# Router scores made in the attention stage, and expert products split into f32r parts

**Profile.** How to read it: one execution, slowest core, us unless ns; L and a number is a source line. 1 busy time by engine, 2 the same in 40 slices (tenths; PEclk the granted TensorE clock), 3 DMA queues, 4 the chain that set the end, 5 groups by cost and what they waited for, 6 DMA issues and landing times. The chain is left out here.

```text
span 2298.4 us, 29243 instructions
## 1 busy us (share of the span) xinstructions
PE 1851.9 (81%) x10402; PEld 1237.6 (54%) x10402; DVE 1267.1 (55%) x2136; ACT 971.3 (42%) x2058; POOL 502.5 (22%) x475
## 2 busy tenths in 40 slices
PE   6837999999999148558747999999999467999990
PEld 3414555565554137435524555555554266888880
DVE  3547777766763485534465776766674253222225
ACT  2312766766667034333303666656566211111111
POOL 2330001001010167523310211313123202222220
PEclk9856999999999668888957999999999757999995
DMA  5886332332410423456793443433340235555544
GB/s 178 252 200 120 75 66 55 86 85 54 104 31 20 135 73 110 129 176 212 231 187 79 86 84 70 104 78 84 84 88 20 69 104 177 195 195 192 192 149 151
DMA packets 159363, 274.74 MB, mean 120 GB/s; under 512 B 18896, under 2 KB 97008, under 8 KB 159248
## 3 DMA queue, kind: packets, MB, share of 16 engines
q1 hardware_dynamic: 143328, 234.29, 38.0%
q0 software_dynamic: 10208, 30.94, 4.1%
q10 hardware_dynamic: 5712, 8.00, 1.7%
HBM read 180.62 MB, written 89.93 MB: 118 GB/s over the span
## 5 line engine op out<-in xcount | busy, mean ns | idle before, releaser
L779 ACT ACTIVATE at_probs<-at_bank 128x512 f32<-128x512 f32 (+3 forms) x1536 | 694.9, 493 | 473.6 <-PE at_bank L935 453.5
L824 DVE TENSOR_REDUCE at_mx<-at_bank 128x2 f32<-128x1024 f32 (+3 forms) x640 | 695.5, 1115 | 244.9 <-PE at_bank L895 152.4
L935 PE MATMUL at_bank<-at_qst,at_kst 128*128 128x512 f32 (+3 forms) x1536 | 528.0, 392 | 39.5 <-DMA at_qst<-at_sh 26.1
L895 PE MATMUL at_bank<-at_kst,at_qst 126*128 126x512 f32 (+3 forms) x1536 | 422.6, 374 | 89.3 <-DMA at_qst<-at_page 35.0
L935 PEld LDWEIGHTS at_bank<-at_qst,at_kst 128*128 128x128 f32 x1536 | 271.3, 190 | 316.2 <-ACT at_probs L779 254.0
L895 PEld LDWEIGHTS at_bank<-at_kst,at_qst 126*128 126x128 f32 x1536 | 265.7, 201 | 152.8 <-issue 66.3
L950 PE MATMUL at_bank<-at_probs,at_vaug 128*32 128x512 f32 (+3 forms) x3072 | 328.8, 500 | 0.7
L732 POOL TENSOR_SCALAR at_xr<-at_xr,at_mv,at_rstd 128x256 f32<-128x256 f32 x64 | 77.1, 1217 | 590.0 <-DVE at_rstd L812 590.0
L746 POOL TENSOR_SCALAR_AFFINE_SELECT at_probs<-at_probs 128x512 f32<-128x512 f32 x128 | 81.2, 634 | 499.8 <-ACT at_probs L779 499.8
L1760 PE MATMUL moe_bank<-moe_xsT,moe_w 128*128 128x256 f32 x736 | 164.8, 383 | 1.2 <-DVE moe_xsT L1670 1.2
L1542 ACT ACTIVATE moe_hid<-moe_bank,moe_small 128x256 f32<-128x256 f32 x92 | 38.5, 470 | 299.4 <-PE moe_bank L1760 299.4
(11 more groups left out here) (200 smaller groups left out, 1868.0 us busy)
## 6 DMA issues: line engine op xcount, KB each, us to landing
moe_w<-e_w1T SPq DMA_DIRECT2D x23, 1024.0 KB, 5.0
moe_w<-e_w2T SPq DMA_DIRECT2D x23, 1024.0 KB, 5.6
qk_parts<-pj_nat SPq DMA_DIRECT2D x64, 256.0 KB
v_parts<-pj_values SPq DMA_DIRECT2D x8, 2048.0 KB, 8.9
at_qst<-qk_parts SPq DMA_DIRECT2D x64, 256.0 KB
at_kst<-qk_parts SPq DMA_DIRECT2D x64, 256.0 KB
qk_parts<-pj_nat SPq DMA_DIRECT2D x32, 512.0 KB, 5.6
at_vaug<-v_parts SPq DMA_DIRECT2D x26, 512.0 KB, 6.5
```

The costliest lines, as they stand in the source:

```text
L779: nc.scalar.activation(probs[:, s % 3, j, off:], bank[:, e % 3, off:], ACT.Exp, scale=SCALE).then_inc(s_ex, 1)
L824: nc.vector.tensor_reduce(out=into, in_=src[:, :, 0:nj * w].rearrange("p b (n w) -> p b n w", n=nj), axis=AX.X, op=ALU.max).then_inc(s_rd, 1)
L895: ins = nc.tensor.matmul(dst[:, par, a * w:a * w + w], qst[G % NBUF][0:RMAX, j, qt * P:(qt + 1) * P], kst[G % NBUF][0:RMAX, j, c * BLK:c * ...
L935: nc.tensor.matmul(bank[:, e % 3, off:], kst[G % NBUF][:, j, kt * P:(kt + 1) * P], qst[G % NBUF][:, j, qb * BLK + off:(qb + 1) * BLK], sta ...
```

**Starting point.**

- median of 3 runs: 2295.39 us (2295.26 to 2300.92)
- the profiled execution's own time: 2299.98 us
- its span in the trace: 2298.4 us
- TensorE busy in the span: 1851.9 us (81%)
- GpSimd busy in the span: 502.5 us (22%)
- slot loop, 1960 to 2240 us: TensorE / VectorE / ScalarE / GpSimd busy: 280.00 / 67.04 / 34.80 / 74.89 us of 280
- slot loop: granted clock, DMA share, rate: 1.00, 0.56, 185 GB/s
- first attention, 300 to 500 us: TensorE / VectorE / ScalarE busy: 195.85 / 147.97 / 135.27 us of 200
- router score reductions in the mixture stage: 32 of 128x256 on VectorE, 11.3 us

**Reference program.**

```python
x = layernorm(x + attention0(x))            # 16 heads, pages of 64
scores = einsum('bsd,d->bs', x, w_router)   # mixture of depths
top_scores, top_idx = top_k(scores, 512)    # per batch of 1024 tokens
update = sigmoid(top_scores) * (gelu(x[top_idx] @ W1 + b1) @ W2 + b2)
x = layernorm(x + x.at[top_idx].add(update))
x = layernorm(x + attention1(x))
# experts: each token goes to one of 8
assign = argmax(x @ centroids.T); alpha = sigmoid(affinity of it)
h = relu(layernorm(x, ln_g[e], ln_b[e]) @ w1[e].T + b1[e])
ye = x + h @ w2[e].T + b2[e]
x = layernorm(x + alpha * ye + (1 - alpha) * x)
```

**Change tried.** Three things change. (1) The scores of batches 0 to 2 are computed in the first attention by VectorE, 34 steps into the next batch, and stored twice, by lane and as a row; the mixture stage loads both. (2) Each expert product is three f32r products, as in the mixture stage. The high parts (w1, w2, tokens, hidden) are copies on ScalarE, the low parts of w1, w2 and the tokens are subtractions on VectorE, and the low part of the hidden tile is four subtractions on GpSimd, in its loop between the gathers and the stores. The hidden tile and the token features have one buffer instead of two, the split weights have one. (3) The inversion of slots uses two tables instead of three.

```diff
 # attention, layer 0
+            scores_of = {step_at[12 * NG * b + 34]: b - 1 for b in range(1, NBATCH)} if layer == 0 else {}
+            def router_scores(b):
+                dve.wait_ge(s_w, 16 * NW)
+                dve.wait_ge(s_y, TT * (b + 1))
+                for t in range(TT):
+                    if TT * b + t:
+                        dve.wait_ge(s_sc, TT * b + t)
+                    nc.vector.tensor_tensor_reduce(out=prod[:, :], in0=xr[:, b % 2, t, :], in1=wr[:, :], scale=1.0, scalar=0.0,
+                                                   op0=ALU.mult, op1=ALU.add, accum_out=sc[:, b, t:t + 1]).then_inc(s_sc, 1)
...
+                if layer == 0 and b and g == 3:
+                    sp.wait_ge(s_sc, TT * b)
+                    sp.dma_start(score_own[b - 1], sc[:, b - 1, :]).then_inc(s_scd, 16)
+                    sp.dma_start(score_d[b - 1].rearrange("(n p) -> p n", p=P), sc[:, b - 1, :], allow_slow_non_contiguous=True).then_inc(s_scd, 16)
...
 # mixture_of_depths
             for b in range(3):
+                sp.dma_start(sc[:, b, :], score_own[b]).then_inc(s_scl[b], 16)
+                sp.dma_start(row[:, b, :], score_d[b].partition_broadcast(P)).then_inc(s_row[b], 16)
                 sp.dma_start(x[:, b, :, :], x_in[b].rearrange("(n p) d -> p n d", p=P)).then_inc(s_x[b], 16)
...
-            scores(0)
-            score_row(0)
-            scores(1)
-            score_row(1)
-            scores(2)
-            score_row(2)
             choose(0)
...
 # experts, gpsimd
                 if j + 2 < NSLOT:
                     pool.wait_ge(s_t, j + 1)
                     load_slots(j + 2)
-                pool.wait_ge(s_ys, j + 1)
+                for n in range(NPAIR):
+                    f = slice(2 * n, 2 * n + 2)
+                    pool.wait_ge(s_hh, NPAIR * j + n + 1)
+                    nc.gpsimd.tensor_tensor(out=hidp[:, 1, f, :], in0=hid[:, f, :], in1=hidp[:, 0, f, :].bitcast(F32), op=ALU.subtract).then_inc(s_hl, 1)
+                pool.wait_ge(s_ys, j + 2)
...
 # experts, scalar: after the relus
+                high_hidden(j, 1)
+                high_hidden(j, 2)
+                high_hidden(j, 3)
+                if following:
+                    high_first(j + 1, turn + i, 1 - i)
+                    act.wait_ge(s_xg, j + 2)
+                    nc.scalar.copy(xsTp[1 - i][:, 0, :, :], xsT[:, :, :]).then_inc(s_xh, 1)
+                    high_second(j + 1, turn + i, 1 - i)
...
 # experts, vector
+            def low_first(j, i):
+                dve.wait_ge(s_w1h, j + 1)
+                nc.vector.tensor_tensor(out=w1p[:, 1, :, :], in0=w1[i][:, :, :], in1=w1p[:, 0, :, :].bitcast(F32), op=ALU.subtract).then_inc(s_w1l, 1)
+                dve.wait_ge(s_xh, j + 1)
+                nc.vector.tensor_tensor(out=xsTp[i][:, 1, :, :], in0=xsT[:, :, :], in1=xsTp[i][:, 0, :, :].bitcast(F32), op=ALU.subtract).then_inc(s_xl, 1)
...
                 if following:
                     gain_shift(j + 1, turn + i, 1 - i)
+                    low_first(j + 1, 1 - i)
...
+                if following:
+                    low_second(j + 1, 1 - i)
...
 # experts, tensor
-                pe.wait_ge(s_w1[i], 16 * turn + 16)
-                pe.wait_ge(s_xg, j + 1)
+                pe.wait_ge(s_w1l, j + 1)
+                pe.wait_ge(s_xl, j + 1)
                 for f in range(FC):
                     for kc in range(DC):
-                        ins = nc.tensor.matmul(hidden_bank(f), w1[i][:, kc, f * P:(f + 1) * P], xsT[i][:, kc, :],
-                                               start=(kc == 0), stop=(kc == DC - 1))
+                        for pw, px in PARTS:
+                            ins = nc.tensor.matmul(hidden_bank(f), w1p[:, pw, kc, f * P:(f + 1) * P], xsTp[i][:, px, kc, :],
+                                                   start=(kc == 0 and (pw, px) == PARTS[0]), stop=(kc == DC - 1 and (pw, px) == PARTS[-1]))
...
+                for f in range(FC):
+                    if f % 2 == 0:
+                        pe.wait_ge(s_hl, NPAIR * j + NPAIR + f // 2 + 1)
+                    for n in range(SUB):
+                        for px, pw in PARTS:
+                            ins = nc.tensor.matmul(bank[:, 6 + n, 0:D], hidp[:, px, f, n * P:(n + 1) * P], w2p[:, pw, f, :],
+                                                   start=(f == 0 and (px, pw) == PARTS[0]), stop=(f == FC - 1 and (px, pw) == PARTS[-1]))
+                        if f == FC - 1:
+                            ins.then_inc(s_o, 1)
```

More of the change, by code:

```diff
@@ L573, with attention @@
 NSTEPS = 12 * NGALL
-def attention(nc, layer, W, x_in, x_out, qk_d, ln_d, v_d):
+def attention(nc, layer, W, x_in, x_out, qk_d, ln_d, v_d, score_d=None, score_own=None):
     with Stage(nc, f"at{layer}") as S:
@@ L587, in attention @@
         PVLAG = 1 if layer == 0 else 2
-        NW = 1 if layer == 0 else 2
+        NW = 2
         RMAX = P - 2
@@ L597, in attention @@
         if layer == 0:
+            wr = S.sb("wr", [P, D]); prod = S.sb("prod", [P, D]); sc = S.sb("sc", [P, NBATCH - 1, TT])
             pagef = S.sb("pagef", [32, T]); page = S.sb("page", [32, T], F32R)
@@ L624, in attention @@
         s_rs = S.sem("rstd_ready"); s_y = S.sem("result_ready"); s_out = S.sem("result_stored")
+        s_sc = S.sem("scores_of_router"); s_scd = S.sem("scores_of_router_stored")
         block = S.block()
@@ L711, in _ @@
                     sp.wait_ge(s_out, 16 * b)
+                    if layer == 0:
+                        sp.wait_ge(s_sc, TT * b)
                     load_tokens(sp, b + 1)
+                if layer == 0 and b and g == 3:
+                    sp.wait_ge(s_sc, TT * b)
+                    sp.dma_start(score_own[b - 1], sc[:, b - 1, :]).then_inc(s_scd, 16)
+                    sp.dma_start(score_d[b - 1].rearrange("(n p) -> p n", p=P), sc[:, b - 1, :], allow_slow_non_contiguous=True).then_inc(s_scd, 16)
             store(NBATCH - 1)
             sp.wait_ge(s_out, 16 * NBATCH)
+            if layer == 0:
+                sp.wait_ge(s_scd, 32 * (NBATCH - 1))
         @block.gpsimd
@@ L769, in _ @@
                 act.dma_start(bo[:, :], W["L1_bout"].partition_broadcast(P)).then_inc(s_w, 16)
+            else:
+                act.dma_start(wr[:, :], W["m_wr"].partition_broadcast(P)).then_inc(s_w, 16)
             load_tokens(act, 0)
@@ L818, in _ @@
                     reciprocal_deviation(turn_of[n])
+                if n in scores_of:
+                    router_scores(scores_of[n])
                 if job[0] == "max":
@@ L1007, in mixture_of_depths @@
         s_x = [S.sem(f"tokens_loaded{b}") for b in range(NBATCH)]
-        s_sc = S.sem("scores_ready"); s_sct = S.sem("scores_transposed"); s_scc = S.sem("score_row_copied")
+        s_sc = S.sem("scores_ready"); s_scl = [S.sem(f"scores_loaded{b}") for b in range(3)]; s_sct = S.sem("scores_transposed"); s_scc = S.sem("score_row_copied")
         s_scd = [S.sem(f"score_row_stored{b}") for b in range(NBATCH)]; s_row = [S.sem(f"score_row_loaded{b}") for b in range(NBATCH)]
@@ L1124, in sigmoid @@
             def sigmoid(b):
-                act.wait_ge(s_sc, TT * b + TT)
+                if b < 3:
+                    act.wait_ge(s_scl[b], 16)
+                else:
+                    act.wait_ge(s_sc, TT)
                 nc.scalar.activation(sig[:, b, :], sc[:, b, :], ACT.Sigmoid).then_inc(s_sig, 1)
@@ L1171, in scores @@
                 for t in range(TT):
-                    if TT * b + t >= 2:
-                        dve.wait_ge(s_sc, TT * b + t - 1)
+                    if t >= 2:
+                        dve.wait_ge(s_sc, t - 1)
                     nc.vector.tensor_tensor_reduce(out=prod[:, t % 2, :], in0=x[:, b, t, :], in1=wr[:, :], scale=1.0, scalar=0.0,
@@ L1177, in score_row @@
             def score_row(b):
-                dve.wait_ge(s_sct, b + 1)
+                dve.wait_ge(s_sct, 1)
                 nc.vector.tensor_copy(scT[:, b, :], bank[0:TT, 4, 0:P]).then_inc(s_scc, 1)
@@ L1200, in choose @@
                 dve.wait_ge(s_row[b], 16)
+                if b < 3:
+                    dve.wait_ge(s_scl[b], 16)
                 for t in range(TT):
@@ L1331, in _ @@
             pe.wait_ge(s_ident, 16)
-            for b in range(3):
-                transpose_scores(b)
-            pe.wait_ge(s_scc, 3)
             transpose_chosen(0)
@@ L1353, in _ @@
                     if b == 1:
-                        pe.wait_ge(s_scc, NBATCH)
+                        pe.wait_ge(s_scc, 1)
                     transpose_chosen(b + 1)
@@ L1393, in experts @@
         xs = [S.sb(f"xs{i}", [P, SUB, D]) for i in range(2)]
-        xsT = [S.sb(f"xsT{i}", [P, DC, TS]) for i in range(2)]
-        hid = [S.sb(f"hid{i}", [P, FC, TS]) for i in range(2)]
+        xsT = S.sb("xsT", [P, DC, TS]); xsTp = [S.sb(f"xsTp{i}", [P, 2, DC, TS], F32R) for i in range(2)]
+        hid = S.sb("hid", [P, FC, TS]); hidp = S.sb("hidp", [P, 2, FC, TS], F32R)
```

(72 more changed lines are left out.)

20 lines of the change are left out of this document (9 added, 11 removed).

**Predicted.** The prediction took one ring through GpSimd's in-order work to bound each experts slot at 18.0 us; 2295 - 12 (mixture) + 3 (attention) + 3 (first splits) + 86 (slots) = 2375 us, range 2335 to 2415.

**Effect.** Run time went up by 6.9%.

The changed kernel took 2456.05 us (median of 4 runs, 2451.32 to 2462.82) against 2297.22 us (2295.26 to 2300.92): a ratio of 1.0692, 95% interval 1.0656 to 1.0727. The prediction was 2375 us with a range of 2335 to 2415: 80 us more than before, and it came to 159.

The account below looks back on a forecast made before the run.

Parts of the forecast that it names:

- The ring: Experts slot loop: addition, stores, landing, gathers, subtractions, products run in one chain; 17.6 us, 18.0 with hold-up, +86 us over 23 slots.
- addition, two stores, landing: Experts slot: 3.33 us from the addition's start to the end of the stores' issue, then 5.22 us landing.
- two gathers: Experts slot: GpSimd's two gathers after the landing take 2.26 us, as in the kernel before.
- four subtractions: Experts slot: GpSimd's four 128x512 subtractions of the hidden tile, 1.29 us each, make 5.2 us.
- The step that failed: Experts slot: the last pair's 12 split products on TensorE take 1.6 us.
- a fallen clock: Experts slot waits: a lower TensorE clock would lengthen the last products; no size given, so the range reaches further up.
- The step that was too small: Experts slot: VectorE's weight subtractions hold up GpSimd a little, taking the slot from 17.6 to 18.0 us.
- strongest case for a faster kernel: Experts slot: landing falls from 5.22 to about 2 us, ring about 14.3 us, kernel 2289 us; faster given 0.07.
- The mixture stage gave 4.6 us, not 12: Mixture stage: with scores and row loaded at once, first ranking starts after 6 us instead of 18.0; -12 us.
- The first attention cost 8.0 us, not 3: First attention: 24 reductions on VectorE with idle time; TensorE sets the pace and waits a little; +3 us.
- the splits ahead of the first slot: Experts stage before its first slot: the splits add 3 us.

**Why the prediction missed: right ring, two of its terms too small.**

**The main cause of the measured slowdown is GpSimd's order of work in the slot loop.** It subtracts the hidden tile's low parts, which the second products need, only after it has waited for the last slot's stores to land and issued two gathers. This joins addition of b2, stores, landing, gathers, subtractions and products into one ring of 21.13 us, where TensorE alone had set 14.25 us. The number that shows it: with the four subtractions moved ahead of that wait and nothing else changed, the kernel took 2293.4 us instead of 2456.1, and a slot 13.70 us. With the experts stage put back whole it took 2305.3 us.

**The ring was foretold, and held.** The prediction named the same chain, with 17.6 us by rows and 18.0 with a small allowance for VectorE holding GpSimd up; it made that +86 us over 23 slots, and the 22 from first to last addition cost +151. The last column is a slot of the kernel in which VectorE's weight subtractions were cut down and TensorE was kept busy through its wait, so that neither of the two costs below is in it:

| part of the ring | predicted us | one slot | the next slot | both costs removed |
|---|---|---|---|---|
| addition, two stores, landing | 8.55 | 8.62 | 8.23 | 8.41 |
| two gathers | 2.26 | 4.01 | 2.26 | 2.26 |
| four subtractions | 5.2 | 4.96 | 6.62 | 5.00 |
| last products, to the next addition | 1.6 | 4.70 | 3.86 | 2.03 |
| sum | 17.6 | 22.29 | 20.97 | 17.70 |

**The step that failed: the 12 products behind the last subtraction, at 1.6 us.** That was the mean of the mixture stage's products and took no account of what the new wait does to TensorE's clock. After some 7 us of idleness the granted clock was 0.50, the second products fell behind the subtractions and needed 3.9 to 4.7 us after the last of these. The prediction spoke of a fallen clock only as a reason for the range to reach further up; it gave it no price, and its range of 2335 to 2415 us reached 40 us either way. The Trainium skill, in "TensorE: Matmul & The Clock Gate", section "What's actually happening", has the array at 1.2 GHz when idle and at 2.4 GHz when busy; the trace agrees, with 0.50 behind the wait and 0.98 from 2170 us on. When plain products filled the wait, the clock stayed at 1.00 and the kernel fell to 2426.6 us, the slot by 1.63 us. Even then 2.0 us passed from the last subtraction to the addition, so 0.4 us of the shortfall has nothing to do with the clock.

**The step that was too small: GpSimd held up "a little", 0.4 us a slot.** VectorE's subtraction of 128x2048 takes 2.3 us; a gather issued beside it took 2.71 us instead of 0.97, or the four subtractions 6.62 us instead of 4.96. With those subtractions cut down the kernel took 2420.6 us, 1.24 us a slot less. The Trainium skill, in "SBUF — State Buffer", section "SBUF: two separate sides", says that VectorE and GpSimd share one pair of ports as an exclusive lock, also for VectorE operations with two SBUF inputs where the GpSimd operation reads SBUF. The rows agree with a block rather than with shared bandwidth: VectorE kept its 2.29 us, and the gather begun 0.41 us after it ended 0.83 us behind its end (2162.70 against 2161.87).

**Together they are most of the miss.** With both costs removed a slot took 18.09 us. The rows without any hold-up had summed to 17.6, so this comes within 0.5 us of the ring; that it also meets the 18.0 forecast is partly luck, since 0.4 of that was for a hold-up that this kernel no longer has. The kernel took 2391.5 us, 64.5 less than the changed kernel, out of a miss of 81 us. Of the 16.5 us that remain, 12.4 are the mixture stage and the first attention (7.4 and 5.0, below).

**The prediction's strongest case for a faster kernel** had the wait for the landing, 5.22 us, stretched by the load of weights issued beside the stores, and falling to 2 us. It did not fall: from the start of the second store to the first gather it was 6.2 us in the trace before (1964.16 to 1970.37) and 6.24 us after. Its premise does fit one row. Behind the last slot's stores, beside which no weights are loaded, the load that waits for their landing was issued 2.45 us after the second store's start, in the kernel before:

```profile
2248.77 0.98 POOL L1519 DMA_INDIRECT token_results<-moe_ys,moe_target  x1 [0.30 <-issue]
2251.22 5.47 SPq L1485 DMA_DIRECT2D moe_xn<-token_results  x4
```

In the changed kernel the load of w2 is still issued at the very start of the stores (2151.10 against 2151.17), so nothing there had changed. No run moved that load, so this stays a reading of rows.

**The mixture stage gave 4.6 us, not 12.** The prediction took 12 us off because the first ranking of tokens would start 6 us into the stage instead of 18. It did start 6.4 us in, and its result, the slots of the sort, was ready at 805.0 us, 15.9 us earlier in the stage than before. But GpSimd's order gives the sort its place behind the split of w1, the stage's first weights, and that waits for their load:

```profile
791.57 1.28 DVE L1221 TENSOR_SCALAR_CACHE_REDUCE mod_hit<-mod_row,mod_sc 128x1024 bf16<-128x1024 f32 x1
...
815.94 1.25 DVE L1249 SCALAR_TENSOR_TENSOR mod_gate<-mod_chosen,mod_sig 128x8 f32<-128x8 f32 x1 [10.26 <-ACT mod_sig L1154]
```

```profile
812.67 4.50 POOL L1127 TENSOR_TENSOR mod_w1p<-mod_w,mod_w1p 128x2048 fp32r<-128x2048 f32 x1 [33.09 <-ACT mod_w1p L1169]
817.34 1.11 POOL L1108 DMA_INDIRECT tokens_by_rank<-mod_x,mod_slot  x1 [0.17 <-issue]
```

These are VectorE's and GpSimd's timelines in the stage after, which starts at 785.15 us. The copy of w1 on ScalarE began 25.5 us into the stage (26.8 before), so the first sort began only 3.8 us earlier (32.2 against 36.0 us in), and VectorE stood 10.26 us waiting for a sigmoid that ScalarE has behind the same copies. The forecast followed VectorE's chain and left out the other one.

**The first attention cost 8.0 us, not 3,** and 8.0 again with the experts stage put back. What it had been given is 24 score reductions on VectorE, in blocks of eight, 10.2 us in all. Between 150 and 770 us the waits of TensorE's first-pass products for VectorE's maxima went from 10.2 to 14.7 us; where the rest of the 8.0 us comes from was not tested.

**The 9.0 us gained before the first slot's addition are no effect of the change that can be relied on.** They lie in the products that choose each token's expert: from the first to the last of them it was 31.1 us before, at a granted clock of 0.54, and 22.4 us after, at 0.77. With the experts stage put back it was 30.9 us and the whole stretch 105.0 us; with the subtractions moved 31.1 and 104.6; with the weight subtractions cut down 22.4 and 95.7. So the same new experts stage met both, and at the slower clock it took 104.6 us against 105.0 for the old one: the 3 us forecast for the splits ahead of the first slot do not show.

**What to carry to other kernels.**

When work is put on an engine that runs in order, look at what it already waits for. GpSimd was busy 27% of the time in the slot loop before, and four subtractions of 1.3 us each fitted easily; put behind the wait for a landing they and what followed from them (a lower clock, and VectorE's hold on GpSimd) cost 151 us over 22 slots; put ahead of it, the loop was 12 us shorter than before the change (301.5 against 313.5). And price such a ring with what a new wait brings: TensorE's clock after the wait, and the other engine's long operations beside GpSimd's.

The same holds for a gain: data that is ready 16 us earlier is worth only the lead that the next engine's order lets through, here 3.8 us.

**What the runs showed of the hardware.**

- Extra TensorE work in a wait made the kernel faster: 14 plain f32 products of 128x256 a slot (6.2 us) kept the granted clock at 1.00, and the time fell from 2456.1 to 2426.6 us.
- A VectorE subtraction with two inputs in SBUF stretched not only GpSimd's arithmetic but the issue of its indirect DMAs: 0.99 to 3.07 us for a store, 0.97 to 2.71 us for a gather. A store stretched in this way landed no later (6.24 us from its start to the next gather, against 6.16 us without the stretch), so the longer row cost nothing.
- The hold went the other way too. A VectorE subtraction of 128x512, 0.69 us by itself, took 6.22 us where a gather and GpSimd's four subtractions ran beside it, and ended 0.55 us after the last of them (2123.24 against 2122.69); one of 128x2048 took 3.66 us in place of 2.29 where it began during them.
- At full clock 48 split products of 128x256 took 5.92 to 6.01 us, against 7.07 us for 16 plain f32 ones, which the trace shows as 32.
